# Node transfers on ScalarE's queue, more single rows on SyncE's, edge scores by units

### What does this kernel compute?

```python
h = relu(layernorm(x))                                  # per node
feat_src = (h @ W2s + b2s).reshape(n, H, F)             # used at src of each edge
feat_dst = (h @ W2d + b2d).reshape(n, H, F)             # used at dst of each edge
en, ev = feat_src[src], feat_dst[dst]
e = sum(leaky_relu(en + ev, 0.2) * attn, -1)            # one score per edge and head
ee = exp(e - segment_max(e, dst)[dst])
alpha = ee / max(segment_sum(ee, dst)[dst], 1e-9)
msg = softmax(en * edge_attr * alpha, axis=-1)          # over the 32 features
g_sum = segment_sum(msg, dst).sum(heads)
out = x + (h + g_sum) @ W1 + b1
```

### Which lines change?

SyncE does single rows only. Of the source rows, seven columns (189 to 195) are fetched one by one in place of four, so GpSimd gathers three columns fewer. The indices are first copied by ScalarE to DRAM and back into one partition (`single_idx`), so that SyncE loads 28 of them into registers at once. And the rows of columns 0 to 3 are stored one by one by SyncE, so GpSimd scatters four columns fewer; their indices take the same way by DRAM, with 24 to a load, and an index out of range makes the hardware skip the transfer.

The node chunks' stores and loads go to ScalarE's queue, placed by hand between its operations. On ScalarE the square root of the nodes is put ahead of the ReLU of a group's second unit.

`edge_score` runs per unit, right behind `edge_unit`, in place of once per group. For the second block the maximum and the subtraction leave it and stand at the head of each of the block's last parts.

```diff
-    SINGLE = 4
+    SINGLE = 7
     SINGLE0 = C - SINGLE
+    AT_ONCE = 4
+    STORED = 4
+    STORED_AT_ONCE = 6
...
-            for m in range(M):
-                u, n = CHUNKS[m]
-                sp.wait_ge(s_done, u + n)
-                move(m, False)
-                if m + XB < M:
-                    sp.wait_ge(s_store[m % XB], 32 * (m // XB + 1))
-                    move(m + XB, True)
...
+            sp.wait_ge(s_single_idx, 32)
+            for q in range(EP // AT_ONCE):
+                n = AT_ONCE * SINGLE
+                _, nodes = nc.values_load_multi_w_load_instructions(
+                    single_idx[0:1, q * n:(q + 1) * n], engines=[mybir.EngineType.SP], min_val=0, max_val=N - 1,
+                    skip_runtime_bounds_check_because="src has nodes of x")
+                for i, v in enumerate(nodes):
+                    p, j = q * AT_ONCE + i // SINGLE, SINGLE0 + i % SINGLE
+                    sp.dma_start(ends[p:p + 1, 0, j, :], x[ds(v, 1), :]).then_inc(s_single, 16)
+            sp.wait_ge(s_row, 1)
+            sp.dma_start(scat_single.rearrange("(p c) w -> p (c w)", c=STORED), scat_idx[:, 0:STORED]).then_inc(s_single_idx, 16)
+            sp.wait_ge(s_single_idx, 48)
+            sp.dma_start(single_idx[0:1, 0:EP * STORED], scat_single.rearrange("(a p) w -> a (p w)", a=1)).then_inc(s_single_idx, 16)
+            sp.wait_ge(s_single_idx, 64)
+            for b in range(XB):
+                sp.wait_ge(s_store[b], 32 * len(range(b, M, XB)))
+            for p0 in range(0, EP, STORED_AT_ONCE):
...
+                    sp.dma_start(out[ds(v, 1), :], base[p:p + 1, j, :], bounds_check="skip_entire_dma").then_inc(s_single_scat, 16)
...
-                    for j in range(c0 + c, c0 + c + m):
+                    for j in range(max(c0 + c, STORED), c0 + c + m):
                         store_rows(scat_idx[:, j:j + 1], base[:, j, :])
...
+            def node_store(m):
+                act.wait_ge(s_done, CHUNKS[m][0] + CHUNKS[m][1])
+                move(act, m, False)
+            def node_load(m):
+                act.wait_ge(s_store[m % XB], 32 * (m // XB))
+                move(act, m, True)
...
+                if m - 1 < M:
+                    node_store(m - 1)
                 if m < M:
                     node_square(m)
...
-                for i in range(len(UNITS[g])):
-                    edge_relu(g, i)
+                edge_relu(g, 0)
                 if m < M:
                     node_sqrt(m)
+                for i in range(1, len(UNITS[g])):
+                    edge_relu(g, i)
...
+                if m - 1 + XB < M:
+                    node_load(m - 1 + XB)
...
+            def edge_score(g, i):
...
+                dve.wait_ge(s_leak, q + 1)
+                V.tensor_tensor(of, of, attn_ps.rearrange("p (a j) -> p a j", a=1).to_broadcast([EP, m, HF]), ALU.mult
+                                ).then_inc(s_watt, 1)
+                if g < GA:
+                    dve.wait_ge(s_er, q + 1)
+                    V.reduce_max(largest, products, AX.X).then_inc(s_mx, 1)
...
+                if k:
+                    products = er[:, cols, :].rearrange("p c (h f) -> p (c h) f", h=H)
+                    V.reduce_max(mxe[:, 0:H * n], products, AX.X).then_inc(s_mx3, 1)
+                    dve.wait_ge(s_mx3, u + 1)
+                    V.tensor_tensor(products, products, over(mxe[:, 0:H * n]), ALU.subtract).then_inc(s_shift3, 1)
                 V.tensor_scalar(floor[:, :, 0:n], full[:, :, cols], 1e-9, None, ALU.max).then_inc(s_floor, 1)
```

More of the change, by code:

```diff
@@ L307, in gnn_kernel @@
         s_single = sem("s_single")
+        s_single_idx = sem("s_single_idx")
         s_again = sem("s_again")
@@ L389, in gnn_kernel @@
         s_closeps = sem("s_closeps")
+        s_mx3 = sem("s_mx3")
+        s_shift3 = sem("s_shift3")
         s_scat = sem("s_scat")
+        s_single_scat = sem("s_single_scat")
         s_softmax = sem("s_softmax")
@@ L445, in next_of, with move @@
             return v[:, EXT0[k] + 2:EXT0[k] + 2 + COLS[k]]
+        def move(engine, m, out_of_x):
+            u, n = CHUNKS[m]
+            for p0, p1 in ((0, PA), (PA, PN)):
+                here = xm[m % XB][p0:p1, 0:n * U, :]
+                there = slice(u * U, (u + n) * U)
+                if out_of_x:
+                    engine.dma_start(here, x_n[p0:p1, there, :]).then_inc(s_load[m % XB], 16)
+                else:
+                    engine.dma_start(out_n[p0:p1, there, :], here).then_inc(s_store[m % XB], 16)
         block = ctx.enter_context(nc.Block(no_gpsimd_drain=True))
@@ L490, in _ @@
             for m in range(1, XB):
-                move(m, True)
+                move(sp, m, True)
             load_attr(1)
-            for m in range(M):
-                u, n = CHUNKS[m]
-                sp.wait_ge(s_done, u + n)
-                move(m, False)
-                if m + XB < M:
-                    sp.wait_ge(s_store[m % XB], 32 * (m // XB + 1))
-                    move(m + XB, True)
-                if m == 0:
-                    sp.wait_ge(s_sorted, 1)
-                    sp.wait_ge(s_src[1], 16 * IDX_DMAS[1])
-                for p in range(EP * m // M, EP * (m + 1) // M):
-                    _, edges = nc.values_load_multi_w_load_instructions(
-                        src_idx[p:p + 1, SINGLE0:C], engines=[mybir.EngineType.SP], min_val=0, max_val=N - 1,
-                        skip_runtime_bounds_check_because="src has nodes of x")
-                    for j, v in enumerate(edges):
-                        sp.dma_start(ends[p:p + 1, 0, SINGLE0 + j, :], x[ds(v, 1), :]).then_inc(s_single, 16)
+            sp.wait_ge(s_single_idx, 32)
@@ new lines, in _ @@
+            sp.wait_ge(s_row, 1)
[6 more added lines that the diff above has]
+            for p0 in range(0, EP, STORED_AT_ONCE):
+                e0, e1 = p0 * STORED, min(p0 + STORED_AT_ONCE, EP) * STORED
+                _, nodes = nc.values_load_multi_w_load_instructions(
+                    single_idx[0:1, e0:e1], engines=[mybir.EngineType.SP], min_val=0, max_val=N - 1,
+                    skip_runtime_bounds_check_because="a DMA to NOWHERE is skipped")
+                for i, v in enumerate(nodes):
+                    p, j = p0 + i // STORED, i % STORED
+                    sp.dma_start(out[ds(v, 1), :], base[p:p + 1, j, :], bounds_check="skip_entire_dma").then_inc(s_single_scat, 16)
@@ L510, in _ @@
+            sp.wait_ge(s_single_scat, 16 * EP * STORED)
         @block.gpsimd
@@ L1106, in edge_score @@
-            def edge_score(g):
-                c0, n = GROUPS[g]
-                dve.wait_ge(s_base, FIRST[g + 1])
-                V.tensor_tensor(leak[:, 0:n, :], leak[:, 0:n, :],
-                                attn_ps.rearrange("p (a j) -> p a j", a=1).to_broadcast([EP, n, HF]), ALU.mult).then_inc(s_watt, 1)
-                edge_max(g)
-                dve.wait_ge(s_watt, g + 1)
-                V.reduce_sum(score[:, :, c0:c0 + n].rearrange("p h c -> p c h"),
-                             leak[:, 0:n, :].rearrange("p c (h f) -> p c h f", h=H), AX.X).then_inc(s_score, 1)
-                edge_shift(g)
+            def edge_score(g, i):
+                c, m = UNITS[g][i]
+                q = FIRST[g] + i
+                cols = slice(GROUPS[g][0] + c, GROUPS[g][0] + c + m)
+                products = er[:, cols, :].rearrange("p c (h f) -> p (c h) f", h=H)
+                largest = mxe[:, 0:H * m]
+                of = leak[:, c:c + m, :]
+                dve.wait_ge(s_leak, q + 1)
[4 more added lines that the diff above has]
+                    V.reduce_max(largest, products, AX.X).then_inc(s_mx, 1)
+                dve.wait_ge(s_watt, q + 1)
+                V.reduce_sum(score[:, :, cols].rearrange("p h c -> p c h"), of.rearrange("p c (h f) -> p c h f", h=H), AX.X
+                             ).then_inc(s_score, 1)
+                if g < GA:
+                    dve.wait_ge(s_mx, q + 1)
+                    V.tensor_tensor(products, products, over(largest), ALU.subtract).then_inc(s_shift, 1)
```

44 lines of the change are left out of this document (22 added, 22 removed).

### What does the profiler show before the change?

How to read it: one execution, slowest core, us unless ns; L and a number is a source line. 1 busy time by engine, 2 the same in 40 slices (tenths; PEclk the granted TensorE clock), 3 DMA queues, 4 the chain that set the end, 5 groups by cost and what they waited for, 6 DMA issues and landing times.

```text
span 747.6 us, 7698 instructions
## 1 busy us (share of the span) xinstructions
PE 313.8 (42%) x1873; PEld 251.4 (34%) x1873; DVE 487.7 (65%) x751; ACT 183.5 (25%) x278; POOL 562.0 (75%) x592
## 2 busy tenths in 40 slices
PE   0055558565446464745547374554213122217100
PEld 0054346454234453544436263442101111117000
DVE  4854887867685969596876777865776656662000
ACT  0312223212142333323242424312212222220000
POOL 6777777777777777777777777777777777677777
PEclk9995698695668878686969697866555555555555
DMA  1897234134131323222131212100000000000000
GB/s 36 257 258 157 69 70 124 39 99 123 14 104 34 83 55 82 57 69 69 26 84 14 69 14 69 42 10 8 8 9 9 12 12 11 10 12 13 12 12 10
DMA packets 27331, 42.33 MB, mean 57 GB/s; under 512 B 14326, under 2 KB 23779, under 8 KB 24029
## 3 DMA queue, kind: packets, MB, share of 16 engines
q1 hardware_dynamic: 6104, 32.30, 15.1%
q0 software_dynamic: 18752, 9.00, 7.9%
q10 hardware_dynamic: 2430, 0.54, 0.3%
HBM read 26.39 MB, written 16.04 MB: 57 GB/s over the span
## 4 chain that ended last, share of the span: by engine, by line
POOL 73%; issue 25%; POOLq 1%; DMA 0%; SPq 0%; DVE 0%; PE 0%
POOL ends L521 48%; POOL out_dram L585 25%; POOLq L585 1%; DMA dst_ext<-in_dst_dram 0%; SPq L458 0%; POOLq L533 0%; DVE cont L898 0%; SPq L430 0%; DVE downs L900 0%; SPq L455 0%; PE ps_te L729 0%; DVE unsorted L902 0%; POOLq L534 0%; POOLq L596 0%; POOLq L582 0%
## 5 line engine op out<-in xcount | busy, mean ns | idle before, releaser
L585 POOL DMA_INDIRECT out_dram<-ends,scat_idx x196 | 191.1, 975 | 62.4 <-issue 62.1
L521 POOL DMA_INDIRECT ends<-in_x_dram,dst_idx x196 | 186.6, 952 | 59.7 <-issue 59.7
L521 POOL DMA_INDIRECT ends<-in_x_dram,src_idx x192 | 181.7, 946 | 60.4 <-issue 57.9
L775 PE MATMUL ps_te<-ident,xce 128*128 128x128 f32 x98 | 27.5, 435 | 139.4 <-DVE xce L1080 122.6
L754 PE MATMUL ps_om<-w_blocks,htm 128*125 128x128 f32 x400 | 73.3, 310 | 0.0
L775 PEld LDWEIGHTS ps_te<-ident,xce 128*128 128x128 f32 x98 | 17.5, 217 | 146.6 <-DVE xce L1080 125.0
L754 PEld LDWEIGHTS ps_om<-w_blocks,htm 128*125 128x125 f32 x400 | 62.6, 198 | 0.0
L800 PE MATMUL ps_te<-ident,ends 128*128 128x128 f32 x49 | 15.7, 394 | 96.2 <-ACT ends L683 91.6
L741 PE MATMUL ps_tm<-ident,xcm 125*128 125x125 f32 x200 | 34.3, 299 | 46.1 <-DVE xcm L1037 35.2
L1045 DVE TENSOR_TENSOR xm<-ps_om,xm 125x512 f32<-125x512 f32 x50 | 32.6, 684 | 22.7 <-PE ps_om L754 22.7
L637 ACT ACTIVATE htm<-ps_tm 128x500 f32<-128x500 f32 x50 | 29.4, 588 | 70.4 <-PE ps_tm L741 70.4
(11 more groups left out here) (199 smaller groups left out, 824.1 us busy)
## 6 DMA issues: line engine op xcount, KB each, us to landing
xm<-in_x_dram SPq DMA_DIRECT2D x12, 896.0 KB
out_dram<-xm SPq DMA_DIRECT2D x12, 896.0 KB
ends<-in_x_dram SPq DMA_DIRECT2D x512, 0.1 KB
er<-in_edge_attr_2x_dram SPq DMA_DIRECT2D x1, 3696.0 KB
ends<-in_x_dram,dst_idx POOLq DMA_INDIRECT x196, 2.5
out_dram<-ends,scat_idx POOLq DMA_INDIRECT x196, 2.1
ends<-in_x_dram,src_idx POOLq DMA_INDIRECT x192, 2.5
er<-in_edge_attr_2x_dram SPq DMA_DIRECT2D x1, 2048.0 KB, 10.4
```

Source lines behind the costliest of these rows:

```text
L521: nc.gpsimd.indirect_dma_start(ends[:, side, j, :], None, x, bass.IndirectOffsetOnAxis(ap=idx[:, j:j + 1], axis=0)).then_inc(done, 16)
L585: nc.gpsimd.indirect_dma_start(out, bass.IndirectOffsetOnAxis(ap=idx, axis=0), of, None, bounds_check=N - 1, oob_is_err=False).then_inc(s_ ...
L775: t = nc.tensor.transpose(ps_te[:, o * EP:(o + 1) * EP], flat(xce[:, side, c + a * G:c + (a + 1) * G, :]), ident[0:EP, 0:EP])
```

### How fast was the old version?

| | |
|---|---|
| device time, median of 3 runs | 748.59 us (748.52 to 748.75) |
| the profiled execution | 749.23 us |
| its span, first to last instruction | 747.6 us |
| GpSimd busy | 562.0 us, 75% |
| VectorE busy | 487.7 us, 65% |
| TensorE busy with matmuls | 313.8 us, 42% |
| ScalarE busy | 183.5 us, 25% |

### Faster or slower?

The kernel now needs 1.1% less time.

The change was forecast at 739.7 us (737.0 to 744.0). It takes 740.66 us (median of 4 runs, 739.57 to 741.2), beside 748.56 for the kernel before (748.25 to 748.75): a ratio of 0.9893 (95%: 0.9876 to 0.991), 7.9 us less where 8.9 were expected. The profiled execution took 741.2 us, its span is 739.5.

What follows compares the result with a forecast made beforehand. GpSimd's transfer count times its beat was taken to bound the kernel: 749.23 less 8.9 gives 740.3, and 739.7 us as the runs' median lies 0.64 lower; range 737.0 (without the pause) to 744.0 (with the node store's wait).

Steps and rivals of the forecast that it cites:

- GpSimd's count times its beat: GpSimd's transfers: three gathers at 1.25 and four scatters at 1.28 us fewer, 8.9 us saved, if nothing else becomes late.
- the last node store: Before GpSimd's first scatter: lands near 486, GpSimd there at 486.6; 0 to 2 us of waiting, taken as 0.
- The register load: SyncE's load of 28 indices at once: taken as 0.75 us, from 0.545 for one index and 0.563 for four.
- rival 2: SyncE's register load goes by the index: 3.9 us for 28, about 841 us in all; chance 0.03.
- the signs that the prediction named: In the traces: GpSimd's beat unchanged, SyncE's rows 0.43 us apart, loads under 1.1, fetch over before 480, second fixes near 710.
- Its cover of 14 to 54 us: SyncE's fetch ends at 436 us, at worst 476, and is wanted when the last gathers are in, about 490.
- the first rows: Second block's first rows from VectorE: ready at 536 us, taken by GpSimd at 565.
- the second fixes: VectorE's second row of fixes: ready at 710 us (716 if nothing was gained), taken by GpSimd at 720.8.
- The stores: SyncE's 512 single-row stores: 0.43 us a row, 237 us with loads, from 486.5 to 723; cover 10 us.
- Rival 1: SyncE's stores end last: decides from 0.452 us a row, slower than before from 0.469; 762.6 at 0.50; chance 0.12.
- the scores by units: VectorE's score code: equal work, more instructions; last parts 13.8 us apart for 11.85, no end moved but groups 10 to 12.
- The single pause: One GpSimd pause of 2.78 us at 634.84; its loss would make the time 737.

Runs made afterwards that it cites:

- the change's second trace: The trace of the unaltered change run once more as base for the last group of runs: 741.24 us, ratio 0.9887 against the kernel before.
- the old score code: The change with the scores as before, once per group, second block's maximum and subtraction back in its groups: 740.18 us, ratio 0.9888.
- the stores alone: The change with four columns fetched by SyncE instead of seven, four columns still stored by it: 744.81 us, ratio 0.9943.
- the run with none stored: The change with all 512 stored rows' indices out of range and loads of 1, 2, 4, 8, 16 and 24 indices in turn: 739.84 us.
- run 24: Not a run's number: the text reads "in one run", then "24 indices"; that run is the run with none stored, 739.84 us.

### Why was the prediction right, and where it was off?

**GpSimd's count times its beat: right.** In the profiled executions the span fell from 747.57 to 739.46. From the first scatter's start to the last one's: 254.74 before, 249.56 after, 5.18 us less for a predicted 4 x 1.28 = 5.12. From the first gather to the first scatter: 486.55 and 483.53, 3.02 less for a predicted 3.75. The first gather started 0.12 later. Medians of the beat are 1.249 and 1.276 us before, 1.249 and 1.277 after, so SyncE's stores beside it did not change it.

**What was missed: 1 us** (0.8 in the profiled executions). 0.7 of it stands in the gathers: the prediction took the beat of the earlier trace rows for all 385. Between 100 us and the first scatter some are over 0.1 us longer, those that meet VectorE's operations on two inputs in SBUF: by 1.8 us in sum after and by 1.3 before, which is 0.5 of the 0.7 (the rest are smaller differences), by 2.0 in the change's second trace, by 0.57 with the old score code and by 2.3 with the stores alone. How many meet depends on where VectorE's operations fall against GpSimd's beat, and that differs between kernels and between executions of one. In the change's second trace the wait for the last node store adds 0.5. The runs of before lie within 0.4 to 1.4 us of each other, those of the change within 1.6 and 2.0.

**The register load: mis-sized, and the chance of rival 2 with it.** The prediction drew a line through 0.545 us for one index and 0.563 for four and took 0.75 for 28. The first of these is a load on VectorE, the second one on SyncE: the line joined two engines and two sizes of up to 16 bytes, between which a load hardly grows (0.27 us for one index and 0.31 for four in the run with none stored). It took 1.90. Three of the signs that the prediction named did not come, though its time did: loads under 1.1 us, a fetch over before 480, stores from about 487. The fetch's 64 us of delay divide into its late start, 8 (35.96 behind a first load, after 6 us of waiting for the index row to come back from DRAM), the 31 other loads, 41 (64.1 for 31 x 0.75), and the rows, 15 (400.5 / 896 = 0.447 us for 0.43; the 31 long issues together take 24 us more than 31 of 0.225 would). Its cover of 14 to 54 us was gone: the fetch ended 10 us past its 490. The end was not touched, since the covers behind it, 27 us for the first rows and 10 for the second fixes, took it up. Rival 2's price from the Trainium skill, 926 us, did not come, as all of the change's loads start at a multiple of 16 bytes. That they do follows from 28 and 24 indices to a load and was not looked at.

**The stores: right in the end, by two errors.** They began 20 us late, and the 22 loads cost 1.65 us in the median, not 0.75, some 18 us more in all; from 1.2 us on rival 2 saw the cover gone. But 266 of 512 rows are skipped at 0.08 us an issue, so that a row takes 0.34 us (0.26 skipped, 0.41 stored) and not 0.43. They end 23.5 us before the last scatter starts. Rival 1 was given 0.12; its decision point of 0.452 us a row was never near.

**The last node store, the second fixes, the scores by units: right, the store just so.** The store was issued 0.8 us later than predicted and held nothing up in the first trace; in the second it cost 0.5 us, within the 0 to 2 of which the prediction took 0. ScalarE waited once for a store to land, 2.6 us ahead of its first node load at 76.85, as that store was issued only at 62.28, where the prediction saw stores some 30 us old. The fixes came 1.3 us later and some 10 before they are taken; the scores changed no end, in the change or without it.

**The single pause** of the earlier trace rows did not go: 2.95 us, for 3.00 in GpSimd's waits before. In every kernel traced here it comes right behind the 113th scatter, whatever the number of gathers, of fetched or of stored rows; what it is stays open.

### What carries over to other kernels?

An engine that issues transfers back to back is bounded by their number: move some of them to idle queues, and then count in each new queue what every row costs, the register load first. A load's price isn't read from a smaller one; have it start at a multiple of 16 bytes. When a cover is spent, look at what is behind it: here the fetch used up all of its own time and group 12 waited, and only the next buffer in the row kept the end where it was.

### What did the hardware show that was not expected?

- Register loads by pieces of 16 bytes: in one run 24 indices took 1.42 and 1.46 us with a start at a multiple of 16 bytes, 4.89 to 4.92 with another; 28 took 1.90 in the change.
- A transfer that is skipped for its index takes 0.073 to 0.093 us to issue, one that is done about 0.22.
- SyncE's issue of a single row takes up to 1.38 us right behind ScalarE's bulk issues, which take 0.78 us a pair there, and at most 0.33 with the same transfers on SyncE.
- A gather or scatter of GpSimd that starts while VectorE is in an operation with both inputs in SBUF is longer by about what that operation has still to run, less 0.12 to 0.26 us: 0.60 left, 0.41 longer; 0.31 left, 0.19 longer. With one input, or the second one in PSUM, nothing of it is seen, nor with five operations that a gather met within 0.06 us behind their start. The Trainium skill (SBUF — State Buffer, section Who interferes with whom) says that a VectorE instruction with two SBUF inputs contends with a GpSimd instruction that reads SBUF; the traces agree but for those five. To give L1271 and L1280 an input in PSUM in the first block too would save up to 2 us here, by the sums of 1.8 and 2.0 above; it wasn't tried.
